# One node table with seven dump rows, written behind the last gather, in place of four tables

**Profiler page.** One profiled execution on the slowest core, in us unless ns is written; L12 is line 12 of the kernel. 1 busy time (PEld: TensorE's weight loads), 2 busy tenths in 40 slices (PEclk: granted clock), 3 DMA queues, 4 the chain that ended last, 5 costly groups with the idle time before them and its releaser, 6 DMA issues.

```text
span 3075.7 us, 55240 instructions
## 1 busy us (share of the span) xinstructions
PE 2838.8 (92%) x18391; PEld 2581.0 (84%) x18391; DVE 2303.7 (75%) x6041; ACT 1798.2 (58%) x3180; POOL 2211.0 (72%) x1689
## 2 busy tenths in 40 slices
PE   4777747699999999999999999999999999999998
PEld 3666635589999999999999999999999999999998
DVE  5665576577777777777777777777777777777776
ACT  3555435356666666666666666666666666666664
POOL 5655555577777777777777777777777777777773
PEclk9788778899999999999999999999999999999999
DMA  6444356455555555555555555555555555555551
GB/s 150 99 112 106 89 137 212 125 129 148 145 149 149 149 147 145 144 145 144 145 149 146 144 146 147 147 144 145 144 145 145 146 146 148 147 146 146 146 138 62
DMA packets 596928, 430.65 MB, mean 140 GB/s; under 512 B 430521, under 2 KB 533471, under 8 KB 596644
## 3 DMA queue, kind: packets, MB, share of 16 engines
q1 hardware_dynamic: 563908, 348.13, 38.8%
q0 software_dynamic: 31616, 77.93, 13.7%
q10 hardware_dynamic: 1120, 1.05, 0.1%
HBM read 247.76 MB, written 179.26 MB: 139 GB/s over the span
## 4 chain that ended last, share of the span: by engine, by line
PE 80%; POOL 1%; DMA 0%; DVE 0%; ACT 0%; issue 0%; SPq 0%; DVEq 0%; POOLq 0%; ACTq 0%
PE ps_f L1470 35%; PE ps_x L1509 9%; PE ps_t L1485 6%; PE ps_t L1487 6%; PE ps_a L1485 6%; PE ps_a L1487 6%; PE ps_t L1486 6%; PE ps_a L1486 6%; POOL arena L696 0%; ACT arena L867 0%; DMA arena<-z_rows 0%; POOL arena L714 0%; DMA z_rows<-arena 0%; DMA arena<-sums,node_rows 0%; POOL zt_lo L734 0%
## 5 line engine op out<-in xcount | busy, mean ns | idle before, releaser
L847 ACT ACTIVATE act_hi<-ps_f,hidden_bias 128x512 fp32r<-128x512 f32 x784 | 538.2, 686 | 923.8 <-PE ps_f L1470 923.3
L1330 DVE TENSOR_TENSOR act_lo<-ps_f,act_hi 128x512 fp32r<-128x512 f32 x784 | 539.9, 689 | 468.5 <-ACT ps_f L848 401.7
L1470 PE MATMUL ps_f<-zt_hi,ffn_hi 128*128 128x512 f32 x1568 | 618.8, 395 | 7.2 <-DVE act_lo L1330 5.6
L1470 PE MATMUL ps_f<-zt_hi,ffn_lo 128*128 128x512 f32 x1568 | 620.2, 396 | 0.0
L1470 PE MATMUL ps_f<-zt_lo,ffn_hi 128*128 128x512 f32 x1568 | 618.0, 394 | 0.0
L848 ACT ACTIVATE ps_f<-ps_f,hidden_bias 128x512 f32<-128x512 f32 x784 | 511.0, 652 | 0.0
L696 POOL DMA_INDIRECT arena<-sums,node_rows x391 | 404.5, 1034 | 111.9 <-issue 92.6
L1485 PE MATMUL ps_a<-ffn_hi,act_hi 128*128 128x256 f32 x1568 | 439.8, 280 | 0.0
L1487 PE MATMUL ps_a<-ffn_hi,act_lo 128*128 128x256 f32 x1568 | 439.1, 280 | 0.0
L1485 PE MATMUL ps_t<-ffn_hi,act_hi 128*128 128x256 f32 x1560 | 438.1, 281 | 0.0
L1486 PE MATMUL ps_a<-ffn_lo,act_hi 128*128 128x256 f32 x1568 | 437.9, 279 | 0.0
(11 more groups left out here) (243 smaller groups left out, 6665.2 us busy)
## 6 DMA issues: line engine op xcount, KB each, us to landing
xb<-in_x SPq DMA_DIRECT2D x97, 512.0 KB, 5.0
z_rows<-arena SPq DMA_DIRECT2D x97, 512.0 KB
arena<-z_rows SPq DMA_DIRECT2D x388, 128.0 KB
out<-arena SPq DMA_DIRECT2D x97, 512.0 KB, 4.3
h_rows<-h SPq DMA_DIRECT2D x96, 512.0 KB
arena<-h_rows SPq DMA_DIRECT2D x384, 128.0 KB
msgs<-arena SPq DMA_DIRECT2D x49, 256.0 KB
arena<-msgs SPq DMA_DIRECT2D x49, 256.0 KB, 6.9
```

Of the source, the lines that this page charges most:

```text
L847: act.activation(act_hi[:, m % AB, :], ps_f[:, m % 2, :], ACT.Gelu, bias=hidden_bias[:, m:m + 1]).then_inc(act_hi_ready, 1)
L1330: dve.tensor_tensor(act_lo[:, m % AB, :], ps_f[:, m % 2, :], act_hi[:, m % AB, :].bitcast(F32), ALU.subtract).then_inc(act_lo_ready, 1)
L1470: ins = pe.matmul(ps_f[:, m % 2, 0:cols], ffn1[a][:, k, m * P:(m + 1) * P], zt[b][:, i.par, k, 0:cols], start=(j == 0), stop=(j == 3 * KC ...
```

**Timings so far.**

| What | Value |
|---|---|
| Time, median of 3 runs | 2961.14 us (2961.07 to 2968.86) |
| Span of the profiled execution | 3075.7 us |
| Own time of the profiled execution | not among the three shown |
| Busy: PE, DVE, ACT, POOL | 92%, 75%, 58%, 72% |
| Last gather of edges starts | 359.3 us |
| Sums, from the first multiply to the last | 446.3 to 551.7 us |
| Node loop | from about 585 us to the end |

**Reference program.**

```python
h = relu(layernorm(x))
# h plays the part of x below; every node also has an edge to itself
x_src, x_dst = h @ W_src.T, h @ W_dst.T            # 8 heads of 32
alpha = leaky(sum(x_src[src] * a_s) + sum(x_dst[dst] * a_d))
a = softmax of alpha over the edges of one dst     # segment max, exp, segment sum
out = segment_sum(x_src[src] * a * ew, dst) + bias
g = layernorm(out + h) * ln1_g + ln1_b
ff = gelu(g @ W1.T + b1) @ W2.T + b2
return x + layernorm(g + ff) * ln2_g + ln2_b
```

**Modification.** All 98 scatters stand behind the last gather, in one piece, and write one table. The table has seven dump rows for each partition: chunk c dumps in row c mod 7 and waits for the scatter seven before it. The numbers of the dump rows come from one more iota (`dump_i`) and a cast. The scatters' wait for `target_ready` and `rows_cleared` moves to the first of them. The three rstds of node groups stand ahead of scatters 14, 26 and 78. There is one fill and one load of the table, and DVE's minimum is gone; POOL waits for the load itself ahead of the record gathers. The load no longer waits for the first record (`rec_made`), since it needs no space that the softmax used.

```diff
-RB = 4
+DUMPS = 7
...
-PLACE_AT = range(4, 49, 3)
-RSTD_AT = (len(PLACE_AT) + 8, len(PLACE_AT) + 18, len(PLACE_AT) + 58)
+RSTD_AT = (14, 26, 78)
...
-    row_of = [nc.dram_tensor(f"row_of_{i}", (NROWS + P, 1), I32, kind="Internal").ap() for i in range(RB)]
+    row_of = nc.dram_tensor("row_of", (NROWS + DUMPS * P, 1), I32, kind="Internal").ap()
...
-            for i in range(RB):
-                sp.dma_start(row_of[i][0:NR, :].rearrange("(p t) o -> p (t o)", p=P), node_rows[:, :]).then_inc(rows_cleared, 16)
+            sp.dma_start(row_of[0:NR, :].rearrange("(p t) o -> p (t o)", p=P), node_rows[:, :]).then_inc(rows_cleared, 16)
...
+            pool.iota(dump_i.rearrange("p (a b) -> p a b", b=DUMPS), pattern=[[0, NCH // DUMPS], [P, DUMPS]], base=NROWS, channel_multiplier=1).then_inc(consts, 1)
...
-                b = c.off % RB
-                wait_count(pool, rows_stored[b], 16 * c.before(RB))
+                b = c.n % DUMPS
+                wait_count(pool, rows_stored[b], 16 * (c.n // DUMPS))
                 pool.sem_inc(pool_gate, 1)
-                pool.indirect_dma_start(row_of[b], bass.IndirectOffsetOnAxis(ap=records[:, c.n, 0:1], axis=0),
+                pool.indirect_dma_start(row_of, bass.IndirectOffsetOnAxis(ap=records[:, c.n, 0:1], axis=0),
                                         records[:, c.n, 1:2], None).then_inc(rows_stored[b], 16)
...
             def pair(j):
                 gather(j)
-                if j.n == PLACE_AT[0]:
-                    pool.wait_ge(target_ready, 1)
-                    pool.wait_ge(rows_cleared, 16 * RB)
-                if j.n in PLACE_AT:
-                    place(Step(0, PLACE_AT.index(j.n), NCH))
             pool.wait_ge(in_order, 1)
             steps(pool, pair, 0, NPAIR, *PAIR_LOOP)
-            steps(pool, place, len(PLACE_AT), NCH, NCH, NCH, RB)
-            for i in range(RB):
-                pool.wait_ge(rows_stored[i], 16 * ((NCH + RB - 1 - i) // RB))
-            pool.wait_ge(rec_made, 1)
-            for to, of in zip([node_rows[:, :]] + [other_rows[:, i, :] for i in range(RB - 1)], row_of):
-                pool.dma_start(to, of[0:NR, :].rearrange("(p t) o -> p (t o)", p=P)).then_inc(node_rows_in, 16)
+            pool.wait_ge(target_ready, 1)
+            pool.wait_ge(rows_cleared, 16)
+            steps(pool, place, 0, NCH, NCH, NCH)
+            for i in range(DUMPS):
+                pool.wait_ge(rows_stored[i], 16 * (NCH // DUMPS))
+            pool.dma_start(node_rows[:, :], row_of[0:NR, :].rearrange("(p t) o -> p (t o)", p=P)).then_inc(node_rows_in, 16)
...
-            pool.wait_ge(node_rows_set, RB - 1)
+            pool.wait_ge(node_rows_in, 16)
...
-            link(dve.tensor_copy(trash, flag_i), flag_sum, 1)
+            link(dve.tensor_copy(dump_f, dump_i), flag_sum, 1)
...
-            dve.wait_ge(node_rows_in, 16 * RB)
-            for i in range(RB - 1):
-                link(dve.tensor_tensor(node_rows[:, :], node_rows[:, :], other_rows[:, i, :], ALU.min), node_rows_set, i + 1)
```

More of the change, by code:

```diff
@@ L137, in build @@
     NQ = GR // SQ
-    assert D == KC * P and NODES < NR <= NROWS and NCH % 2 == 0 and NCH < P and EP % BLOCKS == 0 and NPAIR > max(RELU2_AT, PLACE_AT[-1]) and NCH > RSTD_AT[2] and D == 2 * P and QS * KC * SQ == D
+    assert NCH % DUMPS == 0 and D == KC * P and NODES < NR <= NROWS and NCH % 2 == 0 and NCH < P and EP % BLOCKS == 0 and NPAIR > RELU2_AT and NCH > RSTD_AT[2] and D == 2 * P and QS * KC * SQ == D
     sums = nc.dram_tensor("sums", (EP + P, D), F32, kind="Internal").ap()
-    row_of = [nc.dram_tensor(f"row_of_{i}", (NROWS + P, 1), I32, kind="Internal").ap() for i in range(RB)]
+    row_of = nc.dram_tensor("row_of", (NROWS + DUMPS * P, 1), I32, kind="Internal").ap()
     msgs = nc.dram_tensor("msgs", (EP, D), F32, kind="Internal").ap()
@@ L220, in build @@
         target_i, place_i = records[:, :, 0], records[:, :, 1]
-        trash, flag_f = part([1]), part([1])
+        part([1])
+        flag_f = part([1])
         flag_i = part([1], I32)
@@ L237, in build @@
         edge_max, edge_sum = part([2, HEADS]), part([2, HEADS])
-        minus_dst = part([NCH])
+        minus_dst, dump_f = part([NCH]), part([NCH])
         edges_end = used[0]
@@ L276, in build @@
         moved = h[:, 1, 2, 0:6].bitcast(I32)
+        dump_i = h[:, 1, 0, 0:NCH].bitcast(I32)
         used[0] = 0
@@ L314, in build @@
          scan_step ends_ready ends_turned carry_ready carry_turned diff_ready exp_ready sums_ready sums_carried coef_ready coef_turned coef_out
-         vals_ready line_turned distance_made eq_ready agg_done rec_made fix_in fix_step fix_pe fix_made fix_stored target_ready target_step node_rows_set
+         vals_ready line_turned distance_made eq_ready agg_done rec_made fix_in fix_step fix_pe fix_made fix_stored target_ready target_step
          sp_gate pool_gate dve_gate node_rows_in
@@ L328, in build @@
         x_in = [sem(f"x_in_{i}") for i in range(NB)]
-        rows_stored = [sem(f"rows_stored_{i}") for i in range(RB)]
+        rows_stored = [sem(f"rows_stored_{i}") for i in range(DUMPS)]
         gathered = [sem(f"gathered_{i}") for i in range(XB)]
@@ L608, in _ @@
             pool.iota(flag_i, pattern=[[1, 1]], base=NROWS, channel_multiplier=1).then_inc(consts, 1)
-            pool.wait_ge(consts, 10)
+            pool.iota(dump_i.rearrange("p (a b) -> p a b", b=DUMPS), pattern=[[0, NCH // DUMPS], [P, DUMPS]], base=NROWS, channel_multiplier=1).then_inc(consts, 1)
+            pool.wait_ge(consts, 11)
             pool.affine_select(out=ident[:, :], in_=ident[:, :], compare_op=ALU.not_equal, fill=1.0, base=0,
@@ L779, in _ @@
                 act.dma_start(att[:, n, :], a.to_broadcast([P, D])).then_inc(weights_in, 16)
-            act.wait_ge(consts, 13)
+            act.wait_ge(consts, 14)
             act.wait_ge(weights_in, 16 * 6)
@@ L919, in _ @@
             dve.wait_ge(cols_in, 16 * 4)
-            dve.wait_ge(consts, 13)
-            link(dve.tensor_copy(trash, flag_i), flag_sum, 1)
+            dve.wait_ge(consts, 14)
+            link(dve.tensor_copy(dump_f, dump_i), flag_sum, 1)
             link(dve.tensor_tensor(target_f, dst_i, next_i, ALU.is_gt), flag_sum, 2)
@@ L991, in _ @@
             link(dve.tensor_scalar(minus_dst, dst_f[:, 1:NCH + 1], -1.0, None, ALU.mult), target_step, 4)
-            link(dve.tensor_scalar(target_f, dst_f[:, 1:NCH + 1], trash, None, ALU.subtract), target_step, 5)
+            link(dve.tensor_tensor(target_f, dst_f[:, 1:NCH + 1], dump_f, ALU.subtract), target_step, 5)
             link(dve.tensor_tensor(target_f, target_f, last, ALU.mult), target_step, 6)
-            dve.tensor_scalar(target_i, target_f, trash, None, ALU.add).then_inc(target_ready, 1)
+            dve.tensor_tensor(target_i, target_f, dump_f, ALU.add).then_inc(target_ready, 1)
             def message(j):
@@ L1387, in _ @@
         def _(pe):
-            pe.wait_ge(consts, 13)
+            pe.wait_ge(consts, 14)
             pe.wait_ge(flag_sum, 3)
```

3 lines of the change are left out of this document (1 added, 2 removed).

**Estimate beforehand.** PE's node loop holds most of the chain, but the change acts ahead of it, where POOL's issue was taken to bound the gather loop. Terms -18.9 + 0.4 + 0.1 = -18.4 us took 2961.1 to 2943 us, range 2934 to 2957.

**After the run.** The edit saved 0.52% of the run time.

| | Median | Range, runs |
|---|---|---|
| Before | 2964.35 us | 2961.07 to 2968.86, 4 |
| Changed | **2947.64 us** | 2945.58 to 2948.86, 4 |
| Ratio | **0.9948** | 95% interval 0.9933 to 0.9962 |

The change is 16.7 us faster, 0.5%. The rows ahead of the prediction come from an execution of the kernel before that took over 100 us more than its other runs, so this part compares the changed kernel with two further profiled executions of the kernel before, called the first (2971.27 us, span 2969.5) and the second (2967.35 us, span 2965.6).

The account below looks back on a forecast made before the run.

Parts of the forecast that it names:

- The 15 scatters leave the gather loop: Gather loop: each scatter there costs POOL's turn about 1.4 us; removing them gives -18.9 us, bounds -15.2 and -21.0.
- Rival B: Gather loop: held by ACT waiting for PE, not by POOL's issue, so no gain, 2960 us; chance 14%.
- Fourteen scatters ahead of the first rstd: Behind the last gather: fourteen, not eight, take 17.8 of 39.3 us in which the rstd waits for DVE; cost 0.
- Twelve between the first and the second rstd: Twelve scatters, not ten, with 1.1 us free before the Exp: cost 0 to 1.9 us, taken as +0.4.
- Fifty-two ahead of the third rstd: Fifty-two scatters, not forty, end by 496.5 us at the latest; ACT wants the result at 515.72; cost 0.
- Rival A: Third rstd comes late because the runs' sum stage is shorter; 7 us late gives 2950 us; chance 12%.
- Twenty at the end, one load, no minimum: End of the sums: twenty scatters, not twenty-five; records and fix come later, minima (1.76 us) run under another wait; 0.
- Residual add: Add behind the table loads (2.35 us) moves forward and meets another DVE edge multiply; 0, at best -2.5 us.
- Fills: Start-up: three table fills fewer on SP's queue, some 5 us of transfer not waited for by name; 0, at best -3.
- Rival C: Seven scatters in flight in one table slow each other; at 2.0 us each the gain is gone; slower, chance 5%.
- The signs that the forecast named: Wrong if turns stay above 14 us, scatters average over 2 us, or ACT waits over 2 us for second or third rstd.
- The carried-over 114.6 us: Gap between the profiled span and the runs' median, 2961.1 us, carried over unscaled; main worry, as covers may be thinner.

Follow-up runs that it names:

- experiment 4: Changed kernel with 45 of its 98 scatters back between the gathers, one behind each pair from pair 4 on; 2997.18 us, ratio 1.0107.
- experiment 3: Changed kernel with 15 scatters back between the gathers and rstds at 23, 33 and 73, one table kept; 2962.00 us, ratio 0.9993.
- Experiment 8: Changed kernel with the second rstd ahead of scatter 16 in place of 26; 2942.27 us, ratio 0.9921.
- experiment 7: Changed kernel with fourteen dump rows and a window of 12 to 14 scatters, pairs sharing a semaphore; 2943.49 us, ratio 0.9929.
- experiment 9: Changed kernel with the second rstd ahead of scatter 32 in place of 26; 2955.76 us, ratio 0.9967.
- Experiment 10: Changed kernel with three more loads of its one table and DVE's three minima put back; 2949.01 us, ratio 0.9952.
- experiment 12: Changed kernel with a window of 12 to 14 scatters and the rstds ahead of scatters 8, 10 and 60; 2938.83 us, ratio 0.9919.

**Why the forecast held, and where its steps did not.**

The forecast was 2943 and the case "faster", and the kernel takes 2947.6. The main mechanism was right. One term was mis-sized, and one that was put at nothing gave something back. That the total came out so near is in part luck: the two errors have opposite signs, and the loop was sized on a trace in which it ran otherwise than in the runs.

*The 15 scatters leave the gather loop, -18.9.* **Right.** The last gather starts 17.6 and 18.2 us earlier than in the two profiles of before, and 18.9 between the means over all profiles (experiment 4); experiment 3 undoes it and the gain is gone, and experiment 4 continues the line to 45. Rival B (held by something else) falls: turns went from 11.3 to 10.0 us. The reading of the turns was off in their size. The trace that it came from had 13.46 and 14.89 us and an idle stretch in each turn, and a scatter's price of 1.4 came out near the 1.3 of a loop where POOL never idles.

*Fourteen scatters ahead of the first rstd, 0.* Hidden, but not by the cover that was named. The first rstd was to sit idle for DVE for more than 10 us. DVE's statistics were there at 290.3, some 24 us behind the last gather where the rows gave 39; fourteen issues would still have fitted, had the fourteenth not waited 7.86 us. The rstd came at 292.78, 2.5 us after it could have. ACT's first normalisation followed another instruction with no idle, so nothing was paid there, but the second rstd inherited the 2.5 us.

*Twelve between the first and the second rstd, +0.4, 0 to +1.9.* **This is the step that failed.** "With seven in flight in place of four I expect fewer waits ... nearer to the low end". From 293.94, the small multiply of the first rstd, to 313.59 are 19.65 us with twelve scatters, 1.6 each, more than the 1.51 that the forecast called the present rate. That rate was itself one trace's: in the two later profiles of before the ten scatters took 16.05 and 21.2 us, 1.6 and 2.1 each. ACT's second normalisation did not end before DVE's subtraction, and the Exp was 5.8 us late. Experiment 8 puts the price at 5.4 us, experiment 7 at 4.2, and experiment 9 shows that each further scatter there is paid whole. Two things were wrong in it. The free 1.1 us at the Exp was not firm: the first of the later profiles of before had it (1.09), the second was itself 4.1 us late. Against these two the Exp of the changed kernel stands 5.8 and 1.7 us further behind DVE's subtraction. And the rate was taken from a stretch without asking what the DMA engines did in it (below).

*Fifty-two ahead of the third rstd, 0.* **Right.** It is ready at 382.51 and ACT's third normalisation, at 389.58, waits for nothing. Rival A falls.

*Twenty at the end, one load, no minimum, 0.* Wrong for the kernel before as it mostly runs. The forecast read there that the fix ends last, and in that long execution it did. In both later profiles of before the tables ended last. The stretch from the last multiply to the fix went from 11.6 or 16.9 us to 7.9. Experiment 10 tells which part did it: not the loads and minima, which cost 1.4 us in the medians when put back, within the spread, but that the last landing now comes ahead of the last multiply. The sums of the changed kernel hide it; those of before did not hide it at a window of four, and those of experiment 3 did at seven. Still, the gain in the medians is small: experiment 3, which has this part alone, is 2 us under the kernel before and not to be told from it.

*Residual add.* As forecast it met another multiply: L1218 at 417.84 took 2.17 us. *Fills, 0*, and *dump numbers, +0.1*: nothing of either can be seen; eight gathers in the start-up take the same in experiment 3 and in the kernel before.

*Rival C, one table slow to write.* It falls. Between 325 and 345 us the changed kernel issued 17 scatters to neighbouring entries of its one table, each some 1.27 us behind the last, and none lost time to a wait. The 64 scatters up to the third rstd took 87.8 us with the second rstd among them, under 1.4 each, where the rival needed 2.0. The Trainium skill (DMA: Bandwidth & Descriptors, "Specifications") has writes under 512 B read, modify and write. That neighbouring entries then wait for each other was the forecast's reading, not the page's; no run here shows such a wait.

*The sum.* -18.9 + 0.4 + 0.1 became, by the second profile of before, -17.6 in the gathers, +3.1 up to the last multiply, -3.7 in front of the fix and -2.1 behind it.

*The signs that the forecast named.* "I am wrong if ... ACT waits for the second or third rstd by more than 2 us": that sign came. The Exp was 5.8 us late for the second rstd, and only the size of this loss kept the forecast in its range. The other two did not come: no turn was above 14 us and a scatter took 1.46 us in the mean ((409.9 - 267.0) / 98). The first rstd did not wait for DVE at all, and the waits for landings did not fall well under 17.8 us.

*The carried-over 114.6 us.* The worry was right and its direction too: from the fix to the end the long trace has 2515.7 us, the two later ones 2515.3 and 2515.5. All that it took more lay ahead of the fix, and the covers behind the gathers were thinner in the runs.

**What to carry to other kernels.**

Check first that the profiled execution takes the time of the runs; where it does not, a slack of a microsecond read from it is no slack, and a second profile is worth more than a finer reading (here the slack was 1.1 us in one, and missing by 4.1 in the next). Moving work out of a loop that is bound by an engine's issue pays its issue time, but the work then stands in front of something else: list what waits behind it on that engine (here the second rstd, for the Exp) and put that ahead of all that it does not need. The number of transfers that may be in flight is to be chosen for the busiest stretch that they stand in, not for their mean latency: here the new order lost 4 us with four in flight and gained with seven.

**What the runs showed of the hardware.**

The waits for landings are not spread over the scatters. This table by stage of the changed kernel has length, busy time of PE, PEld, DVE, ACT and POOL, the granted clock, the share of the DMA engines and GB/s:

```profile
215.00:265.00 50.00, 43.81 (x323) 42.58 (x323) 43.40 (x155) 38.45 (x96) 37.81 (x41) 0.93 0.53 159
...
275.00:295.00 20.00, 17.20 (x138) 16.80 (x137) 13.90 (x49) 9.74 (x28) 9.07 (x11) 1.00 1.10 136
...
325.00:345.00 20.00, 5.22 (x21) 4.29 (x22) 17.13 (x26) 2.15 (x6) 15.12 (x17) 0.50 0.02 0
```

and for the middle one, SP's queue (packets, MB, share) and the loads of x for the first node groups:

```profile
q1 hardware_dynamic: 1001, 2.71, 108.4%
...
xb<-in_x SPq DMA_DIRECT2D x3, 512.0 KB, 15.3
```

The same queue within the gather loop, from 150 to 250 us:

```profile
q1 hardware_dynamic: 2880, 5.24, 14.2%
```

In those 20 us SP issues loads of 512 KB for three node groups, behind a fourth issued at 274.64, and five stores of messages of 256 KB, which are there in the gather loop too. The packets of its queue alone add up to 108% of the time of 16 engines, and a load lands after 15.3 us where the median over the kernel is 5.1. It is not a matter of bytes: 136 GB/s are less than the 159 of the gather loop. By the two rows a packet took 0.35 us in place of 0.08; why, no run tells. The scatters in this stretch, of 128 entries of 4 bytes, wait likewise. With the wide window of experiment 7 POOL hardly waits, and the trace shows for some of the scatters how long they take from issue to landing (us, min/median/max). For those issued from 265 to 275, from 295 to 320 and from 320 to 345:

```profile
DMA to landing us min/median/max: 11.6/13.2/14.8
```

```profile
DMA to landing us min/median/max: 4.3/6.7/9.1
```

```profile
DMA to landing us min/median/max: 2.2/2.4/2.5
```

These rows are thin: they rest on two, four and two scatters, and the profile has a landing for 14 of the 98. In the profile of experiment 12, which has 42, it is 11.6 and 15.4 us for the two issued at 273.3 and 274.6, 9.2 to 11.0 for four issued from 290 to 297, and 2.4 to 3.3 for six issued from 327 to 335. So the same scatter lands after some 2.4 us on quiet engines and after 11.6 to 15.4 among the large loads. That fits all three windows. Four issues of 1.27 us cover 5.1 us, less than the 5.5 of the median landing in experiment 7; seven cover 8.9, all but the busiest stretch; fourteen cover 17.8, more than the longest. Between the gathers, where experiment 3 had a median of 6.3 us to the landing, none of the 15 waited, because they are issued 16.4 us apart. The Trainium skill (DMA: Bandwidth & Descriptors, "Anatomy of one DMA — SWDGE (gpsimd) path") puts the fixed part at some 2 us. The quiet stretch agrees with it; what comes on top goes with other transfers under way. That these loads are the cause was read from the rows, not tried: no run moves them. Nor was it tried whether scatters in flight together could share a dump row, which every kernel here avoids.

The other surprise is the first trace itself. The same kernel took 359.3 us to its last gather in it, and 283.3 to 283.9 in two others, with a mean granted clock of 0.959, 0.978 and 0.976. Within the gather loop, from 100 to 150 us, the table by stage has for it, and for the second later profile:

```profile
100.00:150.00 50.00, 37.53 (x211) 34.91 (x210) 32.24 (x126) 26.45 (x64) 27.55 (x29) 0.76 0.42 108
```

```profile
100.00:150.00 50.00, 41.43 (x307) 39.77 (x308) 45.41 (x174) 37.67 (x95) 37.97 (x40) 0.97 0.69 149
```

A matmul took 0.178 us in the mean in place of 0.135, at a clock of 0.76 in place of 0.97, while the instructions of DVE, ACT and POOL took within 5% of the same time. PE's work stands in the turn that frees a buffer (ACT's copy waits for it in the earlier trace rows), so a slower PE is the likely reason for the idle stretch of each turn. Why the clock was lower, and whether the idle stretches came first, no run here tells.
